# The inverse deviations of a two-layer graph kernel's norms: made by ScalarE in three Newton rounds instead of by GpSimd's power operation

## The chip, the cores and the metric

The kernel runs on one core of one Trainium2 chip. The metric is the device time of one execution in microseconds (us), the median of the runs. The engines are TensorE (PE in the profile; its weight loads are PEld), VectorE (DVE), ScalarE (ACT), GpSimd (POOL) and SyncE (SP).

## What is computed

Two graph layers over 1250 nodes of 512 features, joined by 21250 edges. Cut to what matters:

```
h = relu(norm(x));  x = x + h@wc + bias + mean over edges of (h@wn)[dst]          # first layer
h = relu(norm(x))                                                                # "h1"
agg = sum over edges of (h@rel_W[type] + rel_b[type])[src], / degree
x1 = norm(h + h@self_W + self_b + agg) * ln1_w + ln1_b                           # "x1"
f  = gelu(x1@W1 + b1) @ W2 + b2
x  = x + norm(x1 + f) * ln2_w + ln2_b                                            # "y"
```

Each `norm` needs, for every node, one number: (variance + 1e-5) to the power -1/2.

## The kernel before

**Tiling.** The nodes lie in 10 blocks of 125, one node a partition. The edges are sorted on the chip by their target block and cut into 92 pairs of 2 x 128 edges; block j is complete after pair number DONE[j] = 9, 18, 27, 36, 46, 55, 64, 73, 82, 92. Both layers are a loop over steps i, one pair a step: GpSimd gathers the rows of the pair's edges from a table in HBM by two indirect DMAs (`rows`, a ring of 10 slots, line 420), PE adds them by one-hot matrices into a PSUM bank (`pair`), and VectorE adds the bank to the accumulator of the pair's block (`ACC<-ACC,pair`, line 840, `add_pair`). PE may begin pair n only after VectorE has added pair n-2.

**What is laced in.** All engines run orders written out by hand, and each works through its own order strictly in turn. When a block is complete, its norm and its dense products are spread over the following steps. `slots_at(i, k)` are the blocks j with DONE[j] + k = i. In the first layer, for block j: at step DONE-1 VectorE makes mean and variance (`moments`, lines 848 to 853), at DONE+2 ScalarE makes `h1` (lines 581 and 583), at DONE+4 PE transposes it, and from DONE+6 PE makes five products of two steps each (`units_at`; `mm` banks, two of them). Each of four products leaves its bank in two parts, the high one by ScalarE (`msg_out`, line 593), then the low one by VectorE (line 1063), and then the bank is free again (`mm_free`). ScalarE also scales the sort's one-hots (`paid`, line 453) and sums squares of weights (`raw`, line 445). In the second layer VectorE makes the moments of `x1` at DONE-1, and PE makes x1@W1 for a group of two blocks in eight steps (`w1_at`, W1 steps below: 24 to 31, 42 to 49, 61 to 68, 79 to 86, then two groups of one block). Each product takes one round: PE (`mm<-xT,W_P`), ScalarE's gelu (`gl`, line 632, which frees the `mm` bank), ScalarE's high half (`GP`, line 637), VectorE's low half (`GP`, line 1156); there are two `mm` banks and two `gl` buffers, so gelu u waits for the low half u-2, and PE's product u waits for gelu u-2. The second norm (`y`) has its moments at the steps `out_at` = 38, 43, 56, 61, 75, 80, 93, 98, 102, 112 for blocks 0 to 9.

**The inverse deviation.** VectorE raises `var_ready` with the last operation of `moments`:

```
V.tensor_scalar(negmu, mean, -1.0, None, ALU.mult)
V.tensor_scalar(var, variance, EPS, None, ALU.add).then_inc(var_ready, 1)
```

GpSimd answers in the same order of norms, behind the gathers of the step LAG = 2 later than the moments, with one power operation of 125 x 1 elements (line 389), and raises `rstd_made`. Those who wait for it are ScalarE before `h1` (at DONE+2), VectorE before `x1` (line 1131, at DONE+2) and VectorE in `output` (line 1103, three steps behind the moments of `y`).

## Time and profile before

| | before |
|---|---|
| runs | 758.65, 761.4, 762.41 us; median 761.4 |
| profiled execution | 759.07 us, of which the span of the trace is 757.3 us |
| TensorE's mean granted clock | 0.915 of full speed |
| preparing and sorting, no gathers | 0 to 111 us |
| first layer's loop | 111 to 410 us, then 26 us to the second layer's first gather |
| second layer's loop | 436 to 717 us |
| tail behind the last pair | 717 to 757 us |

A row of the time line gives start and length in us, engine, line, operation and, in brackets, how long the engine had been idle before it and what ended that. "issue", "remote" and a name ending in q mean that the profile saw no instruction of another engine that ended the wait. The granted clock is a share of full speed, 1.00 being 2.4 GHz.

### The profile page before, as it was taken

What the parts mean: (1) busy time and instruction counts of PE and PEld (TensorE: products, weight loads), DVE (VectorE), ACT (ScalarE), POOL (GpSimd) and SP (SyncE); (2) the same over time, 40 slices, a digit from 0 to 9 for tenths busy, and PEclk for the clock granted to TensorE, in tenths of its full rate; (3) what the DMA queues carried; (4) which work ended last, traced back from release to release, by engine and by line L of the source; (5) the groups of instructions that cost most, each with busy time, mean ns of one, the idle gap of its engine ahead of it and who ended that gap; (6) DMA issues with size and microseconds to landing.
All of it is one profiled execution on the core that took longest, in us unless ns stands there. A gap on an engine that the chain in (4) does not pass through costs nothing.

```text
span 757.3 us, 10788 instructions
## 1 busy us (share of the span) xinstructions
PE 609.7 (81%) x3634; PEld 416.6 (55%) x3634; DVE 519.7 (69%) x976; ACT 246.2 (33%) x542; POOL 418.8 (55%) x421
## 2 busy tenths in 40 slices
PE   0379889859989998999999964666778977968884
PEld 0367666535656775676776522344546645646653
DVE  7998789996567777677776345472656766648574
ACT  4887543101563353333331201211301202203232
POOL 0400018887776676566670077786776777777111
PEclk9989999979999999999999956568989989989998
DMA  8334247665687687666762657756666666756301
GB/s 214 103 125 153 88 162 236 196 226 177 201 286 244 175 267 252 192 200 192 230 207 74 207 166 272 253 173 181 179 187 189 195 182 188 200 170 194 77 15 40
DMA packets 52099, 137.65 MB, mean 182 GB/s; under 512 B 9507, under 2 KB 9882, under 8 KB 52046
## 3 DMA queue, kind: packets, MB, share of 16 engines
q0 software_dynamic: 29440, 96.49, 43.0%
q1 hardware_dynamic: 22606, 40.49, 16.8%
q8 instruction: 29, 0.48, 0.2%
q14 instruction: 24, 0.20, 0.1%
HBM read 121.59 MB, written 15.36 MB: 181 GB/s over the span
## 4 chain that ended last, share of the span: by engine, by line
PE 48%; DVE 15%; issue 11%; ACT 8%; DMA 8%; another core or an unknown queue 4%; POOL 3%; DVEq 1%; SPq 1%; POOLq 0%; ACTq 0%
PE mm L1167 22%; PE pair L1167 16%; PE perm_ps L1167 9%; POOL rows L420 3%; DVE ACC L840 3%; DMA rows<-message_table,gidx 3%; ACT paid L453 2%; DMA XA<-in_x_dram 2%; DMA raw<-in_L_gnn_rel_W_dram 1%; ACT raw L445 1%; DMA rows<-beta_table,gidx 1%; DVE stats L850 1%; DVE msg_out L1063 1%; ACT H L472 1%
## 5 line engine op out<-in xcount | busy, mean ns | idle before, releaser
L420 POOL DMA_INDIRECT rows<-beta_table,gidx x184 | 197.6, 1074 | 155.5 <-DVEq L803 72.6
L1167 PE MATMUL pair<-rows,onehot 128*125 128x512 f16 x736 | 230.2, 431 | 58.2 <-issue 25.9
L420 POOL DMA_INDIRECT rows<-message_table,gidx x184 | 189.7, 1031 | 93.3 <-issue 44.2
L840 DVE TENSOR_TENSOR ACC<-ACC,pair 125x513 f32 x184 | 126.5, 687 | 136.6 <-PE pair L1167 81.0
L1167 PEld LDWEIGHTS pair<-rows,onehot 128*125 128x125 f16 x736 | 87.8, 151 | 109.3 <-issue 61.7
L1167 PE MATMUL mm<-REL_W,h1T 128*125 128x512 f16 x480 | 118.5, 385 | 6.9 <-DVE h1T L1055 3.6
L453 ACT ACTIVATE paid<-tileh,pay 125x96 f16<-125x96 f16 x240 | 67.9, 362 | 106.0 <-DVE tileh L783 76.4
L1167 PEld LDWEIGHTS mm<-REL_W,h1T 128*125 128x125 f16 x480 | 60.9, 137 | 41.8 <-issue 4.2
L1167 PE MATMUL perm_ps<-paid,plain 125*128 125x192 f16 x680 | 69.6, 261 | 14.3 <-ACT paid L453 11.0
L1167 PE MATMUL mm<-xT,W_P 128*128 128x250 f16 (+1 forms) x576 | 62.4, 259 | 18.5 <-ACT gl L632 15.7
L1167 PEld LDWEIGHTS pair<-ones,onehot 128*125 128x125 f16 x368 | 55.9, 152 | 36.5 <-issue 12.2
L1167 PEld LDWEIGHTS perm_ps<-paid,plain 125*128 125x128 f16 x680 | 62.1, 104 | 22.9 <-issue 12.5
L1167 PE MATMUL perm_ps<-W_P,GP 128*125 128x512 f16 x240 | 63.7, 408 | 10.6 <-issue 8.4
L1167 PE MATMUL pair<-ones,onehot 128*125 128x1 f16 x368 | 63.9, 174 | 0.9 <-issue 0.9
L1167 PEld LDWEIGHTS mm<-xT,W_P 128*128 128x128 f16 x576 | 47.9, 100 | 28.8 <-ACT gl L632 18.2
L632 ACT ACTIVATE gl<-mm,b_sb,K 128x250 f32<-128x250 f32 (+1 forms) x48 | 25.0, 521 | 108.8 <-PE mm L1167 34.3
L778 DVE TENSOR_TENSOR plain<-iota,row_rep 125x2048 f16<-125x2048 f16 (+1 forms) x44 | 52.2, 1186 | 2.3 <-PE perm_ps L1167 0.5
L389 POOL TENSOR_TENSOR norms_sb<-norms_sb,minus_half 125x1 f32<-125x1 f32 x30 | 20.2, 673 | 57.2 <-DVE norms_sb L853 56.7
L1063 DVE SCALAR_TENSOR_TENSOR msg_out<-mm,K,msg_out 125x512 f16<-125x512 f32 x40 | 29.9, 748 | 28.6 <-ACT msg_out L593 19.0
L1167 PEld LDWEIGHTS perm_ps<-W_P,GP 128*125 128x125 f16 x240 | 32.6, 147 | 28.5 <-issue 12.6
L593 ACT ACTIVATE msg_out<-mm,K 125x512 f16<-125x512 f32 x40 | 27.1, 678 | 56.1 <-PE mm L1167 24.9
L623 ACT ACTIVATE xT<-tr,K 128x500 f16<-128x500 f32 x10 | 6.7, 674 | 89.8 <-PE tr L1316 66.4
(195 smaller groups left out, 692.1 us busy)
## 6 DMA issues: line engine op xcount, KB each, us to landing
message_table<-msg_out SPq DMA_DIRECT2D x40, 224.0 KB
raw<-in_L_gnn_rel_W_dram SPq DMA_DIRECT2D x8, 1024.0 KB, 9.9
raw<-in_L_gnn_W_dram SPq DMA_DIRECT2D x8, 1024.0 KB
rows<-beta_table,gidx POOLq DMA_INDIRECT x184
rows<-message_table,gidx POOLq DMA_INDIRECT x184
XA<-in_x_dram SPq DMA_DIRECT2D x2, 1120.0 KB
beta_table<-beta_out SPq DMA_DIRECT2D x10, 224.0 KB
out_dram<-ob SPq DMA_DIRECT2D x10, 224.0 KB
```

The source lines that it names most:

```text
L389: nc.gpsimd.tensor_tensor(rstd[0:BR, s:s + 1], var[0:BR, s:s + 1], minus_half[0:BR, 0:1], ALU.pow).then_inc(rstd_made, 1)
L420: nc.gpsimd.indirect_dma_start(rows[:, n % RING, :], None, tables[l], bass.IndirectOffsetOnAxis(gidx[:, l, t:t + 1], 0)).then_inc(row_in[n ...
L445: return nc.scalar.activation(of, of, ACT.Square, accum_out=to)
L453: ins = nc.scalar.activation(paid[0:EP, n % 2, c, 1, :], tileh[0:EP, c, :], ACT.Copy, scale=pay2[:, l, col:col + 1])
L472: ins = nc.scalar.activation(H0[0:BR, b, :], XA[0:BR, b, :], ACT.Square, bias=lnsum[0:BR, 1, b:b + 1], accum_out=lnsum[0:BR, 2, b:b + 1])
L593: nc.scalar.activation(msg_out[0:BR, j % 2, m, 0:D], mm[u % 2][0:BR, :], ACT.Copy, scale=K[0:BR, K_REL + m:K_REL + m + 1]).then_inc(msg_hi ...
L632: nc.scalar.activation(gl[:, u % 2, 0:nodes], mm[u % 2][:, 0:nodes], ACT.Gelu, scale=K[:, K_PRE:K_PRE + 1], bias=b1_sb[:, f:f + 1]).then_i ...
L778: V.tensor_tensor(made(plain[0:EP, b, 0:cols, :]), numbers(PAIR), wide(row_rep, PAIR), ALU.is_equal)
L840: V.tensor_tensor(a, a, pair[n % 2][0:BR, 0:D + 1].unsqueeze(1), ALU.add).then_inc(added, 1)
L850: done(V.bn_stats(stats[0:BR, s, :], of))
L1063: V.scalar_tensor_tensor(out=msg_out[0:BR, j % 2, m, D:2 * D], in0=mm[u % 2][0:BR, :], scalar=K[0:BR, K_REL + m:K_REL + m + 1], in1=msg_ou ...
L1167: return nc.tensor.matmul(*a, **k)
```

## The change

VectorE's `moments` gets two more operations: it takes the bits of the variance, shifts them right by one, and subtracts from a constant, which gives a first guess of the inverse root; `var_ready` is now raised by the last of them. For 24 of the 30 norms ScalarE then makes the value by ten activations of 125 x 1 elements, each of which waits for the one before. GpSimd's power operation is left for the six norms whose moments come when its last gathers are out (block 9's `h1` and `x1`, and `y` of blocks 6 to 9). ScalarE does it in step DONE for `h1` and `x1`, and in the step behind the moments for `y`, each time ahead of the other work of that step that stands below it in the code.

```diff
+    LAST_GATHER = NP - LEAD
+    BY_POOL = [("h1", NB - 1)]
...
+            if s >= LAST_GATHER:
+                BY_POOL.append(("x1", j))
...
+            if s >= LAST_GATHER:
+                BY_POOL.append(("y", j))
...
@@ gpsimd
-            def inverse_std(s):
-                norms[0] += 1
-                pool.wait_ge(var_ready, norms[0])
-                nc.gpsimd.tensor_tensor(rstd[0:BR, s:s + 1], var[0:BR, s:s + 1], minus_half[0:BR, 0:1], ALU.pow
-                                        ).then_inc(rstd_made, 1)
+            def inverse_std(name, j, s):
+                if (name, j) in BY_POOL_AT:
+                    pool.wait_ge(var_ready, NORM_AT[name, j] + 1)
+                    nc.gpsimd.tensor_tensor(rstd[0:BR, s:s + 1], var[0:BR, s:s + 1], minus_half[0:BR, 0:1], ALU.pow
+                                            ).then_inc(rstd_pool, 1)
@@ scalar
+            def inverse_std(name, j, s):
+                if (name, j) in BY_ACT_AT:
+                    act.wait_ge(var_ready, NORM_AT[name, j] + 1)
+                    y = rstd[0:BR, s:s + 1]
+                    v, q, f = less_half[0:BR, s:s + 1], square[0:BR, s:s + 1], factor[0:BR, s:s + 1]
+                    done(nc.scalar.activation(v, var[0:BR, s:s + 1], ACT.Copy, scale=-0.5))
+                    for step in range(3):
+                        done(nc.scalar.activation(q, y, ACT.Copy, scale=y))
+                        done(nc.scalar.activation(f, q, ACT.Identity, scale=v, bias=one_half[0:BR, :]))
+                        ins = nc.scalar.activation(y, f, ACT.Copy, scale=y)
+                        if step < 2:
+                            done(ins)
+                    ins.then_inc(rstd_made, 1)
...
+                for j in slots_at(i, 0):
+                    inverse_std("h1", j, j % 2)
                 for j in slots_at(i, LAG):
-                    act.wait_ge(rstd_made, j + 1)
+                    rstd_wait(act, "h1", j)
...
+                for j in slots_at(i, 0):
+                    inverse_std("x1", j, j % 2)
+                for j in out_at(i - 1):
+                    inverse_std("y", j, 2 + j % 2)
                 for j in slots_at(i, TRANS + 1):
@@ vector, moments
-                V.tensor_scalar(var[0:BR, s:s + 1], mv[0:BR, s, 1:2], EPS, None, ALU.add).then_inc(var_ready, 1)
+                done(V.tensor_scalar(var[0:BR, s:s + 1], mv[0:BR, s, 1:2], EPS, None, ALU.add))
+                done(V.tensor_scalar(half_i[0:BR, s:s + 1], var[0:BR, s:s + 1].bitcast(i32), 1, None,
+                                     ALU.logical_shift_right))
+                V.tensor_scalar(rstd[0:BR, s:s + 1].bitcast(i32), half_i[0:BR, s:s + 1], -1.0, FIRST_GUESS, ALU.mult,
+                                ALU.add).then_inc(var_ready, 1)
```

`done` raises a semaphore with the instruction and waits for it before the next one.

The order of ScalarE in the second layer, in the W1 steps 62 to 65 of the third group, is this before:

```order
L632 ACTIVATE gl<-mm0,b1_sb,K 128x250
L637 ACTIVATE GP<-gl,K 128x250
L632 ACTIVATE gl<-mm1,b1_sb,K 128x250
L637 ACTIVATE GP<-gl,K 128x250
L632 ACTIVATE gl<-mm0,b1_sb,K 128x250
```

And this is the same place of the changed kernel (lines 467 to 471 are the ten activations, `newton_sb` their scratch; the second and third rounds repeat the three rows of the first):

```order
L670 ACTIVATE gl<-mm1,b1_sb,K 128x250
L675 ACTIVATE GP<-gl,K 128x250
L467 ACTIVATE newton_sb<-norms_sb 125x1
L469 ACTIVATE newton_sb<-norms_sb 125x1
L470 ACTIVATE newton_sb<-newton_sb,one_half 125x1
L471 ACTIVATE norms_sb<-newton_sb,norms_sb 125x1
...
L670 ACTIVATE gl<-mm0,b1_sb,K 128x250
L675 ACTIVATE GP<-gl,K 128x250
```

The ten activations of block 6's `x1` have come between the high half of one product and the gelu of the next.

The order of GpSimd from the last first-layer gathers to the first second-layer power operations, before:

```order
L420 DMA rows<-beta_table,gidx 128x1024 x8
L389 TENSOR_TENSOR norms_sb<-norms_sb,minus_half 125x1
L420 DMA rows<-message_table,gidx 128x1024 x30
L389 TENSOR_TENSOR norms_sb<-norms_sb,minus_half 125x1
L420 DMA rows<-message_table,gidx 128x1024 x18
```

And of the changed kernel, from the first gather of the first layer to the end:

```order
L438 DMA rows<-beta_table,gidx 128x1024 x184
L406 TENSOR_TENSOR norms_sb<-norms_sb,minus_half 125x1
L438 DMA rows<-message_table,gidx 128x1024 x184
L406 TENSOR_TENSOR norms_sb<-norms_sb,minus_half 125x1 x5
L143 UNCONDITIONAL_BRANCH
```

No power operation is left between two gathers of a layer; 9 have gone from the first layer and 15 from the second.

## Rows read from the trace of the kernel before

**Rows 1.** The page, busy time and share of each engine.

```profile
PE 609.7 (81%) x3634; PEld 416.6 (55%) x3634; DVE 519.7 (69%) x976; ACT 246.2 (33%) x542; POOL 418.8 (55%) x421
```

**Rows 2.** Two stretches: length; busy us (count) of PE, PEld, DVE, ACT, POOL; clock.

```profile
111.00:410.00 299.00, 277.07 (x1607) 185.96 (x1606) 224.18 (x395) 105.61 (x254) 203.34 (x193) 0.98 0.68 212
...
517.00:717.00 200.00, 160.09 (x986) 112.06 (x987) 123.80 (x247) 40.11 (x76) 135.18 (x141) 0.91 0.63 178
```

**Rows 3.** Waits of PE, 436 to 520 us: total, times, longest.

```profile
PE pair L1167 <- DMA rows<-message_table,gidx: 22.0, 13, 6.9
```

**Rows 4.** Waits of PE, 520 to 717 us.

```profile
PE mm L1167 <- ACT gl L632: 12.6, 6, 2.8
```

**Rows 5.** Waits of POOL over the whole span.

```profile
POOL norms_sb L389 <- DVE norms_sb L853: 56.7, 6, 15.1
POOL rows L420 <- PE pair L1167: 55.0, 70, 3.1
```

**Rows 6.** Time line of POOL around one power operation.

```profile
504.17 0.96 POOL L420 DMA_INDIRECT rows<-message_table,gidx  x1 [0.30 <-issue]
505.15 0.58 POOL L389 TENSOR_TENSOR norms_sb<-norms_sb,minus_half 125x1 f32<-125x1 f32 x1
505.91 1.48 POOL L420 DMA_INDIRECT rows<-message_table,gidx  x1 [0.18 <-issue]
```

**Rows 7.** Time line: two dependent small operations on VectorE, two on ScalarE.

```profile
303.38 0.17 DVE L864 TENSOR_SCALAR t_q<-t_f 128x4 int32<-128x4 int32 x1
303.59 0.17 DVE L865 TENSOR_SCALAR s_e<-t_q 128x4 int32<-128x4 int32 x1
...
310.09 0.28 ACT L581 ACTIVATE norms_sb<-norms_sb 125x1 f32<-125x1 f32 x1
310.40 0.81 ACT L583 ACTIVATE h<-ACC,norms_sb 125x512 f32<-125x512 f32 x1
```

**Rows 8.** Time line: moments of block 6's x1, and what follows.

```profile
638.24 0.14 DVE L853 TENSOR_SCALAR norms_sb<-mv 125x1 f32<-125x1 f32 x1
638.96 0.47 DVE L1156 SCALAR_TENSOR_TENSOR GP<-gl,K,GP 128x250 f16<-128x250 f32 x1
639.53 0.56 ACT L632 ACTIVATE gl<-mm,b_sb,K 128x250 f32<-128x250 f32 x1 [4.05 <-DVE GP L1156]
640.15 1.46 PE L1167 MATMUL mm<-xT,W_P 128*128 128x250 f16 x12 [2.75 <-ACT gl L632]
```

**Rows 9.** Time line: a slow product, then the gelu behind block 2's x1.

```profile
526.94 2.68 PE L1167 MATMUL mm<-xT,W_P 128*128 128x250 f16 x12 [1.94 <-ACT gl L632]
531.47 0.56 ACT L632 ACTIVATE gl<-mm,b_sb,K 128x250 f32<-128x250 f32 x1 [4.04 <-issue]
```

**Rows 10.** Time line: block 5's y, then the gelu behind block 8's x1.

```profile
686.50 0.56 ACT L632 ACTIVATE gl<-mm,b_sb,K 128x250 f32<-128x250 f32 x1 [2.37 <-PE mm L1167]
687.82 0.14 DVE L853 TENSOR_SCALAR norms_sb<-mv 125x1 f32<-125x1 f32 x1
689.49 1.45 PE L1167 MATMUL mm<-xT,W_P 128*128 128x250 f16 x12
693.46 0.56 ACT L632 ACTIVATE gl<-mm,b_sb,K 128x250 f32<-128x250 f32 x1 [5.86 <-DVE GP L1156]
```

**Rows 11.** Time line: first layer, ScalarE's queue behind block 2's moments.

```profile
214.67 0.61 ACT L574 ACTIVATE ACC<-zeros 125x514 f32<-125x514 f16 x1
217.60 0.67 ACT L593 ACTIVATE msg_out<-mm,K 125x512 f16<-125x512 f32 x1
218.31 0.75 DVE L1063 SCALAR_TENSOR_TENSOR msg_out<-mm,K,msg_out 125x512 f16<-125x512 f32 x1 [3.41 <-issue]
219.17 1.51 PE L1167 MATMUL mm<-REL_W,h1T 128*125 128x512 f16 x6 [0.45 <-DVEq L1068]
```

**Rows 12.** Time line: first layer, block 4's moments and what follows.

```profile
271.47 0.14 DVE L853 TENSOR_SCALAR norms_sb<-mv 125x1 f32<-125x1 f32 x1
271.53 0.67 ACT L593 ACTIVATE msg_out<-mm,K 125x512 f16<-125x512 f32 x1
```

More of the change, by code:

```diff
@@ L23, in build_gnn @@
     EPS = 1e-5
+    FIRST_GUESS = float(0x5f3759df)
     BR = 125
@@ L114, in build_gnn @@
             NORM_AT["x1", j] = len(NORM_AT)
+            if s >= LAST_GATHER:
+                BY_POOL.append(("x1", j))
         for j in out_at(s):
             NORM_AT["y", j] = len(NORM_AT)
+            if s >= LAST_GATHER:
+                BY_POOL.append(("y", j))
+    BY_ACT_AT = {name: n for n, name in enumerate(name for name in NORM_AT if name not in BY_POOL)}
+    BY_POOL_AT = {name: n for n, name in enumerate(BY_POOL)}
     TRU = {"rank0": 0, "scale_a": 1, "scale_b": 2, "rank1": 3}
@@ L249, in build_gnn @@
         minus_half = sb("minus_half", [P, 5])
+        half_i = sb("half_i", [P, 4], i32)
+        newton_sb = sb("newton_sb", [P, 3, 4])
+        less_half, square, factor = (newton_sb[:, n, :] for n in range(3))
+        one_half = sb("one_half", [P, 1])
         inv = sb("inv", [P, NB])
@@ L270, in build_gnn @@
         mean0, var0, pow0, rstd0 = (sem(n) for n in ("mean0", "var0", "pow0", "rstd0"))
-        var_ready, rstd_made = sem("var_ready"), sem("rstd_made")
+        var_ready, rstd_made, rstd_pool = sem("var_ready"), sem("rstd_made"), sem("rstd_pool")
         sums0 = sem("sums0")
@@ L297, in build_gnn, with rstd_wait @@
         stored = [sem(f"stored{s}") for s in range(2)]
+        def rstd_wait(engine, name, j):
+            if (name, j) in BY_POOL_AT:
+                engine.wait_ge(rstd_pool, BY_POOL_AT[name, j] + 1)
+            else:
+                engine.wait_ge(rstd_made, BY_ACT_AT[name, j] + 1)
         block = ctx.enter_context(nc.Block())
@@ L383, in _ @@
         def _(pool):
-            norms = [0]
-            def inverse_std(s):
-                norms[0] += 1
-                pool.wait_ge(var_ready, norms[0])
-                nc.gpsimd.tensor_tensor(rstd[0:BR, s:s + 1], var[0:BR, s:s + 1], minus_half[0:BR, 0:1], ALU.pow
-                                        ).then_inc(rstd_made, 1)
+            def inverse_std(name, j, s):
+                if (name, j) in BY_POOL_AT:
+                    pool.wait_ge(var_ready, NORM_AT[name, j] + 1)
+                    nc.gpsimd.tensor_tensor(rstd[0:BR, s:s + 1], var[0:BR, s:s + 1], minus_half[0:BR, 0:1], ALU.pow
+                                            ).then_inc(rstd_pool, 1)
             nc.gpsimd.iota(iota_f[:, :], [[1, P]], base=0, channel_multiplier=0, allow_small_or_imprecise_dtypes=True)
@@ L399, in _ @@
             nc.gpsimd.memset(minus_half[:, :], -0.5)
+            nc.gpsimd.memset(one_half[:, :], 1.5)
             nc.gpsimd.memset(tp[:, :], 0.0).then_inc(consts, 1)
@@ L429, in _ @@
                     for j in slots_at(i - LAG, -1):
-                        inverse_std(j % 2)
+                        inverse_std(("h1", "x1")[l], j, j % 2)
                     if l == 1:
                         for j in out_at(i - LAG):
-                            inverse_std(2 + j % 2)
+                            inverse_std("y", j, 2 + j % 2)
         @block.scalar
@@ L617, in _ @@
                     ins.then_inc(w_high, 1)
+                for j in slots_at(i, 0):
+                    inverse_std("x1", j, j % 2)
+                for j in out_at(i - 1):
+                    inverse_std("y", j, 2 + j % 2)
                 for j in slots_at(i, TRANS + 1):
@@ L1098, in output @@
                     dve.wait_ge(stored[j % 2], 32 * (j // 2))
-                dve.wait_ge(rstd_made, NORM_AT["y", j] + 1)
+                rstd_wait(dve, "y", j)
                 settle()
@@ L1128, in _ @@
                     v = xq[0:BR, j % 4, :]
-                    dve.wait_ge(rstd_made, NORM_AT["x1", j] + 1)
+                    rstd_wait(dve, "x1", j)
                     settle()
```

## Prediction, made before the changed kernel was run

> **What bounds the kernel now.** I read first the busy shares of the page [rows 1]: no engine is full, PE leads with 81%, and ScalarE is free two thirds of the time. So the question is which order of waits sets the end, stage by stage. The second view is the busy time by stretch [rows 2]. In the first layer's loop PE is busy 277.1 of 299 us at a granted clock of 0.98: what delays PE there moves the end. In the second layer's loop PE is busy 160.1 of 200 us, VectorE 123.8, GpSimd 135.2, ScalarE 40.1: nobody is full, the engines wait for each other in turn.
>
> The third view is the waits. PE waits for gathered rows 22.0 us in 13 waits between 436 and 520 us [rows 3], and from 520 us on no wait of PE is put down to a gather; there the longest named sum is PE waiting for the gelu, 12.6 us in 6 waits [rows 4]. GpSimd on its side waits 55.0 us in 70 waits for PE to give ring slots back, and its power operations wait for VectorE six times only [rows 5]; these six are the ones that stay on GpSimd. So the gathers run ahead of PE nearly everywhere, and the power operation, when its turn comes, never holds the gathers up by waiting.
>
> **What the change gives.** Between two gathers with a power operation between them pass 0.78 us (505.13 to 505.91), without one 0.30 us [rows 6]. So 24 of them removed give GpSimd 24 x 0.48 = 11.5 us. That is worth something only where PE waits for rows. Of the 24, nine lie in the first layer, where PE is nearly always busy, and two (the later at 505.2 us) in the stretch before 520 us where PE does wait; the other 13 lie behind it. I count one of the two, 0.5 us; bounds: 0, since slots come back late anyway, and 11.5.
>
> **What it costs on ScalarE.** An activation of 125 x 1 takes 0.28 us, and one that depends on it starts 0.31 us after its start [rows 7]. Ten in a row are 10 x 0.31 = 3.1 us, 24 times: 74 us in ScalarE's queue. ScalarE has that time; what counts is what stands behind them. They can't start before the first guess, which is 0.4 us later than the variance was (below). So from the end of the variance row to the end of the ten pass 3.5 us.
>
> The Trainium skill ("VectorE: DVE Perf Modes", the errata section) gives ScalarE 224 cycles plus one per element from SBUF at 1.2 GHz, 0.19 us here, as an estimate 1.9 us for ten; the row's 0.28 us is longer, and by the page the total below would be some 6 us less.
>
> *Second layer.* At the x1 moments of blocks 2, 4, 6 and 8 the W1 products of an earlier group are under way. Block 6 shows the pattern [rows 8]: the variance ends at 638.38, VectorE's low half follows at 638.96, it releases the gelu at 639.53, and PE, idle for 2.75 us, starts its product 0.62 us behind the gelu's start. In the new order the ten activations stand ahead of this very gelu, as the order in the section on the change shows. They end at 638.38 + 3.5 = 641.9; the gelu starts 2.4 us later, and PE, which already waits, too. The gelus at the other blocks stand the same way; the first is at 531.47, the last at 693.46 [rows 9, 10]. Four times 2.4 are 9.6 us. Nothing covers that, since the cover would have to be PE work, and PE is idle there.
>
> The y of blocks 1, 3 and 5 falls into W1 steps too. For block 5 the variance ends at 687.96, while the gelu that now stands behind the ten had started at 686.50 already; it moves to 687.96 + 3.5 = 691.5 and ends at 692.0. PE's product at 689.49, which needs that bank, moves by 2.5 us [rows 10]; and block 8's ten follow directly. For block 1 the same shift ends inside the stall that block 4's x1 makes two steps later, and for block 3 most of it inside waits that are there anyway; I take 0.4 for both. Together 2.9 (bounds 0 and 3 x 2.5 = 7.5). The other x1 and y norms in this layer meet a ScalarE that is idle for long.
>
> *First layer.* Here ScalarE's ten stand ahead of a high half of `msg_out`. For block 2 ScalarE's queue is already late: behind the clearing that ends at 215.28 everything moves by 3.1 us, the high half at 217.60 too, on which VectorE waited 3.41 us at 218.31, which in turn frees the bank for PE at 219.17 [rows 11]. PE is nearly full in this loop, so 3.1 us go to the end. For block 4 the high half started at 271.53, 0.08 us before the variance row's end and moves by 3.6 us [rows 12]; PE has two steps until it needs the bank, some 5 us less the low half, so I take 1. Block 3 is like it: 1. For blocks 5 to 8 the bank has that slack of two steps, and blocks 0 and 1 meet an idle ScalarE: 0. Together 5.1 (bounds 0 and 7 x 3.5 = 24.5, were there no slack at all).
>
> **What it costs on VectorE.** The variance operation was followed at once; now two more follow, each on the one before, at a pitch of 0.21 us [rows 7]: 0.4 us for each of 30 norms, 12 us. For the norms of the four x1 above it is in the 3.5 us. It is on the path where PE waits for an addition or in the tail behind the last pair (x1 of block 9, y of 8 and 9): I take five of them, 2.0 us (bounds 0 and 12).
>
> **The sum.** -0.5 + 9.6 + 2.9 + 5.1 + 2.0 = +19.1 us. Delays in such a chain don't all reach the end, since a later wait with another cause takes some of them in: I let a quarter of the 17.6 us on ScalarE go, a choice and no measurement, and come to 19.1 - 4.4 = +14.7. Against the profiled execution's 759.1 us that makes 773.8. The median of the runs is 2.3 us higher, and single runs spread over 3.8 us; I take 775.
>
> **The rivals.** Half a per cent, 3.8 us, is about what this measurement can tell from no change.
>
> *A. The forecast:* 768 to 781 us. Chance 0.55.
>
> *B. Everything arrives, and the clock adds to it.* The full sum gives 761.4 + 19.1 = 780.5. PE's longer pauses can bring more stretches at the lower clock: the product that follows a wait at 526.94 took 2.68 us against 1.46 at full clock [rows 8, 9]. Four more such stretches with, say, two products and their pairs each are 4 x 2.4 = 10 us: up to 791. For it speaks that the pauses sit where PE already paused. Chance 0.16, over 781 us.
>
> *C. Hidden.* ScalarE's ten fit into its idle time, the delayed gelus only eat waits that PE would have anyway, for instance those called "issue" or "remote", which no row explains. Then 761.4 within 3.8 us. For it speaks ScalarE's 40.1 busy us of 200; against it, that the four gelus are followed by PE within 0.62 us. Chance 0.13. Another 0.07 lies between this and A, 765 to 768 us, with the VectorE part and the first layer alone.
>
> *D. Faster.* GpSimd's queue paces the second layer in truth: its gathers follow each other at 0.95 + 0.30 = 1.25 us for long stretches, and the 15 power operations among them cost 15 x 0.48 = 7.2 us. Then 761.4 - 7.2 = 754. It decides where PE waits for rows behind 520 us; no wait there is put down to them [rows 4], and GpSimd waits for PE instead [rows 5]. Chance 0.09. The Trainium skill ("Perfetto Trace Analysis", Optimizing GPSIMD Operations) advises other engines where possible, as GpSimd is generally slower; by that rule this is the likely case. Here the trace disagrees: one operation of 0.58 us against ten of 0.28.
>
> **The numbers.** Faster is D, 0.09; same is C, 0.13; slower the rest, 0.78. The range of 8 in 10 leaves out D and most of what B has above its middle: 759 to 786 us.
>
> **What would show it.** In the changed profile: (1) 240 new small activations at about 0.28 us with a pitch of 0.31, 24 runs of some 3.1 us; a pitch of 0.2 would take a third off the ScalarE part. (2) PE waiting for the gelu rising from 12.6 us by about 10 to 13 between 520 us and the last pair, with the waits of 2.75 us grown to some 5. (3) In the first layer the wait of 3.41 us for block 2's high half near 6.5. (4) Two more operations of 0.15 to 0.17 us behind each variance. (5) No pause over 0.5 us between gathers that a norm makes, and GpSimd's waits for PE longer by what it saved. (6) The six power operations at the same places, waiting for VectorE as before. The prediction is wrong if PE's waits for the gelu don't grow, if the gelu had slack that I read as none, or if the unexplained waits change by more than the whole sum.

## The result and the profile after

The changed kernel takes 779.2 us (median of 10 runs), the kernel before 760.3 us beside it on the same chip: a ratio of 1.023, 95% interval 1.0194 to 1.0267, or +17.5 us (14.7 to 20.3). The profiled execution spans 778.8 us.

The page's first line after, busy time by engine (before: [rows 1]), then two stretches that answer to [rows 2], the loops of the first and of the second layer, with the same columns:

```profile
PE 614.0 (79%) x3634; PEld 418.2 (54%) x3634; DVE 529.4 (68%) x1036; ACT 319.5 (41%) x782; POOL 401.3 (52%) x398
```

```profile
111.00:422.00 311.00, 281.39 (x1608) 187.25 (x1607) 227.14 (x413) 132.64 (x344) 196.81 (x184) 0.97 0.65 203
532.00:735.00 203.00, 164.14 (x1010) 114.87 (x1009) 128.85 (x275) 80.64 (x207) 124.96 (x126) 0.89 0.61 173
```

ScalarE has 240 activations and 73.3 us more, VectorE 60 operations and 9.7 us more, GpSimd 17.5 us less (24 power operations less and one constant more). Over the whole span no engine is near full. What has grown is time in which PE waits. In the rows from the time line below, rows between those shown are left out.

One run of ten on ScalarE, with VectorE's part ahead of it, on the time line (start, duration, what; block 0's h1):

```profile
154.21 0.14 DVE L891 TENSOR_SCALAR norms_sb<-mv 125x1 f32<-125x1 f32 x1
154.39 0.15 DVE L892 TENSOR_SCALAR half_i<-norms_sb 125x1 int32<-125x1 int32 x1
154.58 0.15 DVE L894 TENSOR_SCALAR norms_sb<-half_i 125x1 int32<-125x1 int32 x1
154.76 0.20 ACT L467 ACTIVATE newton_sb<-norms_sb 125x1 f32<-125x1 f32 x1 [16.41 <-issue]
155.00 0.29 ACT L469 ACTIVATE newton_sb<-norms_sb 125x1 f32<-125x1 f32 x1
155.33 0.39 ACT L470 ACTIVATE newton_sb<-newton_sb,one_half 125x1 f32<-125x1 f32 x1
157.90 0.29 ACT L471 ACTIVATE norms_sb<-newton_sb,norms_sb 125x1 f32<-125x1 f32 x1
```

The ten last from 154.76 to 158.19, 3.43 us, and the guess comes 0.38 us later than the variance did. From the variance row's end to the end of the ten pass 3.84 us, where the prediction had 3.5: it took 0.28 us for each activation, while the one with both a scale and a bias from memory takes 0.39.

**First layer.** ScalarE's queue at block 2's moments, the place of [rows 11]:

```profile
215.53 0.61 ACT L606 ACTIVATE ACC<-zeros 125x514 f32<-125x514 f16 x1
216.05 0.18 ACT L467 ACTIVATE newton_sb<-norms_sb 125x1 f32<-125x1 f32 x1
219.17 0.29 ACT L471 ACTIVATE norms_sb<-newton_sb,norms_sb 125x1 f32<-125x1 f32 x1
219.37 1.89 ACT L477 ACTIVATE raw<-raw 128x2048 f32<-128x2048 f32 x1
221.78 0.67 ACT L627 ACTIVATE msg_out<-mm,K 125x512 f16<-125x512 f32 x1
222.48 0.75 DVE L1105 SCALAR_TENSOR_TENSOR msg_out<-mm,K,msg_out 125x512 f16<-125x512 f32 x1 [6.73 <-issue]
223.34 1.97 PE L1209 MATMUL mm<-REL_W,h1T 128*125 128x512 f16 x4 [3.76 <-DVEq L1110]
```

The ten stand behind the clearing and ahead of everything else. VectorE's wait for the high half grew from 3.41 to 6.73 us, and the wait of PE behind it from 0.45 to 3.76 us. Nothing catches it: +3.3 us for PE from ten activations that hold ScalarE's queue for 3.3 us (216.05 to 219.37).

The prediction gave block 4 (its place before is in [rows 12]) only 1 us:

```profile
277.57 0.14 DVE L891 TENSOR_SCALAR norms_sb<-mv 125x1 f32<-125x1 f32 x1
278.13 0.20 ACT L467 ACTIVATE newton_sb<-norms_sb 125x1 f32<-125x1 f32 x1 [0.41 <-issue]
281.46 0.67 ACT L627 ACTIVATE msg_out<-mm,K 125x512 f16<-125x512 f32 x1
282.16 0.75 DVE L1105 SCALAR_TENSOR_TENSOR msg_out<-mm,K,msg_out 125x512 f16<-125x512 f32 x1 [3.34 <-ACT msg_out L627]
283.02 1.51 PE L1209 MATMUL mm<-REL_W,h1T 128*125 128x512 f16 x6 [0.62 <-DVEq L1110]
287.08 0.69 DVE L878 TENSOR_TENSOR ACC<-ACC,pair 125x513 f32 x1 [0.30 <-issue]
287.87 0.62 PE L1209 MATMUL pair<-rows,onehot 128*125 128x512 f16 x2 [0.85 <-issue]
290.35 1.51 PE L1209 MATMUL mm<-SELF_W,h1T 128*125 128x512 f16 x6 [0.77 <-DVEq L1110]
```

PE's wait for its bank is only 0.62 us. But the rows behind it show what the prediction left out: VectorE, which waits 3.34 us for the high half, works in order too, and the additions of pairs stand behind it. PE's pair at 287.87 waits 0.85 us and starts 0.10 us behind the end of such an addition, and the next product waits another 0.77 us. At their places before, PE made none of these three waits.

**Second layer.** Waits of PE from 532 us to the last pair, answering to [rows 4] (total, times, longest):

```profile
PE mm L1209 <- ACT gl L670: 9.4, 4, 2.7
PE mm L1209 <- issue: 9.3, 3, 4.9
```

The waits put down to the gelu fell from 12.6 to 9.4 us, but the same kind of product now waits 9.3 us under the name "issue" (before, 0.6 us between 520 and 717). Together they went from 13.2 to 18.7 us. This sum doesn't show what ScalarE's activations cost: in the kernel of the experiments in which ScalarE makes no norm at all ("guess alone") it is 12.3 + 6.2 = 18.5 us. So single products have to be looked at. Block 3's y, made two steps ahead of block 6's x1, shows one:

```profile
645.96 0.14 DVE L891 TENSOR_SCALAR norms_sb<-mv 125x1 f32<-125x1 f32 x1
646.52 0.20 ACT L467 ACTIVATE newton_sb<-norms_sb 125x1 f32<-125x1 f32 x1 [7.05 <-issue]
649.85 0.54 ACT L670 ACTIVATE gl<-mm,b_sb,K 128x250 f32<-128x250 f32 x1
650.45 2.68 PE L1209 MATMUL mm<-xT,W_P 128*128 128x250 f16 x12 [2.73 <-issue]
```

The product starts 0.60 us behind the gelu's start (0.62 in [rows 8]), so it is the gelu that it waits for, whatever the name. The same product of the group, the third, started before at 629.98 without a pause. And its twelve matmuls take 2.68 us in place of 1.74: they run at the clock's lower level (granted clock 0.50 from 650.40 to 652.90). Then comes block 6's x1 itself, the place of [rows 8]:

```profile
651.97 0.14 DVE L891 TENSOR_SCALAR norms_sb<-mv 125x1 f32<-125x1 f32 x1
652.52 0.20 ACT L467 ACTIVATE newton_sb<-norms_sb 125x1 f32<-125x1 f32 x1 [0.55 <-issue]
655.85 0.54 ACT L670 ACTIVATE gl<-mm,b_sb,K 128x250 f32<-128x250 f32 x1
656.45 1.46 PE L1209 MATMUL mm<-xT,W_P 128*128 128x250 f16 x12
```

Here, where the prediction worked out its pattern and expected PE's pause to grow from 2.75 to some 5 us, PE doesn't pause at all. It is still busy with products and pairs that it had not got to behind the earlier pause when the gelu comes. From the start of the group's first product to that of its eighth pass 20.5 us (643.11 to 663.62), before 21.8 (625.51 to 647.32).

The pauses of PE, in us, at the products that stand behind the norms in question, in four profiled executions:

| product behind | before | guess alone | four x1 alone | changed |
|---|---|---|---|---|
| x1 of block 2 | 1.35 | 6.11 | 6.37 | 4.89 |
| x1 of block 4 | 2.83 | 2.73 | 5.18 | 1.70 |
| x1 of block 6 | 2.75 | 3.50 | 5.25 | 0 |
| x1 of block 8 | 2.22 | 3.19 | 5.31 | 2.35 |
| y of block 1 | 0 | 0 | 0 | 2.67 |
| y of block 3 | 0 | 0 | 0 | 2.73 |
| y of block 5 | 0 | 0 | 0 | 2.68 |

"Four x1 alone" leaves the y norms to GpSimd. There three of the four pauses are 1.8 to 2.5 us longer than with the guess alone, near the 2.4 us of the prediction. In the changed kernel the y norms make pauses of their own, and the pauses at the x1 behind them shrink.

**The gathers.** GpSimd's waits, answering to [rows 5]:

```profile
POOL rows L438 <- PE pair L1209: 94.2, 89, 4.5
POOL norms_sb L406 <- DVE norms_sb L894: 59.3, 6, 15.0
```

The time saved on power operations is spent waiting for slots: 94.2 us in place of 55.0.

### The profile page after: what moved, and what is told of

The parts are those of the page before. It is cut to its first block, busy times and chain, and to the rows that moved or that the text cites. A ratio compares the mean times of both kernels' runs of the same rounds, so it can differ in the third digit from the quotient of the medians.

```text
span 778.8 us, 11065 instructions
## 1 busy us (share of the span) xinstructions
PE 614.0 (79%) x3634; PEld 418.2 (54%) x3634; DVE 529.4 (68%) x1036; ACT 319.5 (41%) x782; POOL 401.3 (52%) x398
## 4 chain that ended last, share of the span: by engine, by line
PE 47%; DVE 16%; issue 14%; ACT 11%; DMA 6%; another core or an unknown queue 2%; POOL 2%; DVEq 1%; SPq 1%; POOLq 0%; ACTq 0%
PE mm L1209 22%; PE pair L1209 15%; PE perm_ps L1209 9%; DVE ACC L878 3%; ACT paid L485 3%; DMA rows<-message_table,gidx 2%; DMA XA<-in_x_dram 2%; POOL rows L438 2%; ACT raw L477 1%; DMA raw<-in_L_gnn_rel_W_dram 1%; DVE msg_out L1105 1%; ACT H L504 1%; ACT newton_sb L470 1%; DVE stats L888 1%
## 5 line engine op out<-in xcount | busy, mean ns | idle before, releaser
L438 POOL DMA_INDIRECT rows<-message_table,gidx x184 | 187.7, 1020 | 110.8 <-issue 45.3
L878 DVE TENSOR_TENSOR ACC<-ACC,pair 125x513 f32 x184 | 126.5, 687 | 126.2 <-PE pair L1209 73.3
L1209 PE MATMUL mm<-xT,W_P 128*128 128x250 f16 (+1 forms) x576 | 64.5, 265 | 30.8 <-ACT gl L670 13.2
L1209 PEld LDWEIGHTS perm_ps<-paid,plain 125*128 125x128 f16 x680 | 62.3, 104 | 24.3 <-issue 13.2
L1209 PE MATMUL perm_ps<-W_P,GP 128*125 128x512 f16 x240 | 65.3, 416 | 7.1 <-DVEq L1132 7.1
L467 ACT ACTIVATE newton_sb<-norms_sb 125x1 f32<-125x1 f32 x24 | 4.8, 201 | 122.0 <-issue 92.8
L406 POOL TENSOR_TENSOR norms_sb<-norms_sb,minus_half 125x1 f32<-125x1 f32 x6 | 5.5, 919 | 59.3 <-DVE norms_sb L894 59.3
```

Of the source, the lines that this page charges most:

```text
L438: nc.gpsimd.indirect_dma_start(rows[:, n % RING, :], None, tables[l], bass.IndirectOffsetOnAxis(gidx[:, l, t:t + 1], 0)).then_inc(row_in[n ...
L878: V.tensor_tensor(a, a, pair[n % 2][0:BR, 0:D + 1].unsqueeze(1), ALU.add).then_inc(added, 1)
L1209: return nc.tensor.matmul(*a, **k)
```

## Where the time went, stretch by stretch

The table is worked out from the traces: the start of the first matmul of a pair's rows, pair by pair (pairs are counted 0 to 91 in each layer). It gives the difference of each profiled execution to that of before, in us. The kernels are those of the experiments below.

| kernel | start to pair 10 | pairs 10 to 91 | between layers | second layer's pairs | behind the last pair | span |
|---|---|---|---|---|---|---|
| before | 151.15 | 256.71 | 32.80 | 274.54 | 42.08 | 757.3 |
| changed | +0.3 | +12.0 | +0.4 | +5.7 | +3.2 | +21.6 |
| guess alone | +8.7 | -0.6 | +0.4 | +0.8 | +3.1 | +12.4 |
| guess twice | +1.1 | +5.7 | +0.8 | +1.4 | +3.0 | +12.1 |
| control | +1.1 | +2.0 | +0.2 | +0.1 | 0.0 | +3.4 |
| no iteration | +2.5 | +1.7 | +0.4 | +0.6 | +3.2 | +8.3 |
| first layer alone | +0.4 | +11.9 | +0.4 | +0.8 | +3.2 | +16.7 |
| second layer alone | +2.1 | +3.4 | +0.5 | +6.0 | +1.5 | +13.4 |
| four x1 alone | +4.9 | +0.7 | +0.5 | +6.7 | +3.2 | +15.9 |
| behind the step | +0.8 | +12.2 | +0.4 | +7.2 | +3.2 | +23.7 |
| one round | -2.0 | +4.2 | +0.5 | +1.1 | +1.5 | +5.4 |
| six rounds | +0.1 | +35.1 | +0.4 | +29.5 | +3.1 | +68.3 |
| ScalarE alone | 0.0 | +7.8 | 0.0 | +0.9 | 0.0 | +8.6 |
| idle places only | +7.3 | -3.5 | 0.0 | +1.0 | 0.0 | +5.0 |

The first columns scatter. The start was up to 8.7 us late in single executions, ahead of the first norm; a late start is partly won back by pair 28 (2.3 to 2.9 us in the three latest). So a single span doesn't measure a difference of a few microseconds, and the medians below decide on sizes. The last two columns are quiet, and tell the kernels apart by themselves. So does the end of the first layer: over pairs 60 to 91 the control and idle places only lie 0.1 us over before, and it is 0.8 in the four kernels with the guess where GpSimd makes h1 or nobody iterates, 2.1 with the guess made twice, and 3.1 in all three kernels in which ScalarE makes h1 in three rounds.

## The experiments

Each was timed against the kernel before on the same chip (medians there 762.1, 767.0 and 761.5 us on the three chips used). The differences are the ratio less one, times that median. On the chip of the 767.0 us ran one round, six rounds, behind the step and ScalarE alone. The trace of before, at 759.1 us, is from a faster one: up to some 6 us of these four kernels' differences in the table above can be the chip's. The ratios and the differences here don't have this flaw.

| kernel | median us | ratio, 95% | us over before |
|---|---|---|---|
| control | 762.3 | 1.0018, 0.9989 to 1.0047 | +1.4 (-0.8 to 3.6) |
| guess alone | 768.6 | 1.0091, 1.0064 to 1.0118 | +6.9 (4.9 to 9.0) |
| guess twice | 770.9 | 1.0130, 1.0085 to 1.0176 | +9.9 (6.5 to 13.4) |
| no iteration | 767.0 | 1.0066, 1.0038 to 1.0094 | +5.0 (2.9 to 7.2) |
| first layer alone | 776.7 | 1.0194, 1.0161 to 1.0227 | +14.8 (12.3 to 17.3) |
| second layer alone | 772.3 | 1.0136, 1.0088 to 1.0183 | +10.4 (6.7 to 13.9) |
| four x1 alone | 774.9 | 1.0170, 1.0120 to 1.0220 | +12.9 (9.1 to 16.8) |
| one round | 770.3 | 1.0043, 1.0015 to 1.0072 | +3.3 (1.2 to 5.5) |
| six rounds | 826.5 | 1.0784, 1.0747 to 1.0821 | +60.1 (57.3 to 63.0) |
| behind the step | 779.9 | 1.0157, 1.0115 to 1.0200 | +12.0 (8.8 to 15.3) |
| ScalarE alone | 770.8 | 1.0063, 1.0037 to 1.0089 | +4.8 (2.8 to 6.8) |
| idle places only | 762.6 | 1.0009, 0.9980 to 1.0037 | +0.7 (-1.5 to 2.8) |

**Guess alone.** All powers on GpSimd again, VectorE's two operations kept:

```diff
+    BY_POOL = list(NORM_AT)
     BY_ACT_AT = {name: n for n, name in enumerate(name for name in NORM_AT if name not in BY_POOL)}
```

> VectorE makes the first guess behind every variance as in the changed kernel, but all 30 powers stay on GpSimd and overwrite it; ScalarE makes none. The queue theory (the cost is that ScalarE's ten activations stand ahead of gelus and high halves) expects only VectorE's 0.4 us where it is on the path: +2 to +4 us over the kernel before. The rival that VectorE's two more operations for each norm are the larger cost expects +8 to +12 us, 30 times 0.4.

Measured +6.9 us (4.9 to 9.0): above what my theory allowed. The median lies a little under the rival's range, the interval reaches into it. The prediction had 2.0 for it.

**First layer alone, second layer alone, four x1 alone.** The same line with other lists, VectorE's guess everywhere:

```diff
+    BY_POOL = [name for name in NORM_AT if name[0] != 'h1' or name in BY_POOL]
```

> As the changed kernel, but GpSimd makes the inverse deviations of all x1 and y; ScalarE only those of h1 of blocks 0 to 8. The traces of before and of the changed kernel lie 11.6 us further apart at the end of the first layer than at its start. If that is the first layer's own cost and lasts to the end, this kernel takes +11 to +15 us over before (11.6, and up to 3 for VectorE's operations behind it). The rival, that a delay of the first layer is taken in by the second layer's waits, expects +3 to +8.

```diff
+    BY_POOL = [name for name in NORM_AT if name[0] == 'h1' or name in BY_POOL]
```

> As the changed kernel, but GpSimd makes the inverse deviations of all h1; ScalarE only those of x1 and y that it makes in the changed kernel (15). By the traces the second layer's loop and the tail add 5.7 + 3.1 us, with VectorE's part in the first layer 1 to 2 more: +8 to +11 us over before. The prediction on record gave the second layer's ScalarE part alone 12.5 and VectorE 2.0: +12 to +15. If the parts add up, this one and the one with the first layer alone, less the one with the guess alone, come to the changed kernel's +18.

Measured +14.8 and +10.4 us. The first lies in the range of the first expectation, so the second layer's waits don't take in the first layer's delay; the second lies in the range read from the traces, and its interval reaches into that of the prediction. Together, less the guess alone, they make 14.8 + 10.4 - 6.9 = +18.3 us; the changed kernel has +17.5. Within an uncertainty of some 5 us the parts add up. ScalarE's part is 14.8 - 6.9 = 7.9 us in the first layer and 10.4 - 6.9 = 3.5 us in the second, each uncertain by some 3 to 4 us.

```diff
+    BY_POOL = [name for name in NORM_AT if name not in [("x1", j) for j in (2, 4, 6, 8)]]
```

> As the kernel with the guess alone, but the x1 of blocks 2, 4, 6 and 8 on ScalarE, the four for which the prediction on record counted 2.4 us each. If each holds up its gelu and PE by 2.4 us: 9.6 us above the kernel with the guess alone, +13 to +17 over before. If they cost what the whole second layer's ScalarE part was worth by the kernel with the second layer alone (3.5 us for 15 norms): +6 to +10 over before.

Measured +12.9 us, 6.0 above the guess alone, between the two expectations; the intervals exclude neither. The table of stretches says more: in the second layer's pairs this kernel lies 6.7 us over before, as far as the three kernels with all 15 norms (5.7, 6.0, 7.2), while the kernels in which ScalarE makes no norm there, or makes them in one or two rounds, or only at idle places, lie 0.1 to 1.4 over it. So four norms of 15 are enough for the whole of the second layer's part, and the other eleven add nothing to it that these traces show. Block 4's x1 in this kernel, on the time line:

```profile
591.72 0.14 DVE L892 TENSOR_SCALAR norms_sb<-mv 125x1 f32<-125x1 f32 x1
592.28 0.20 ACT L468 ACTIVATE newton_sb<-norms_sb 125x1 f32<-125x1 f32 x1 [3.56 <-issue]
595.61 0.54 ACT L671 ACTIVATE gl<-mm,b_sb,K 128x250 f32<-128x250 f32 x1
596.20 2.68 PE L1210 MATMUL mm<-xT,W_P 128*128 128x250 f16 x12 [5.18 <-ACT gl L671]
```

Here PE's pause is the 5 us that the prediction named (2.73 with the guess alone), and the product behind it runs at half the clock (granted clock 0.50 from 596.20 to 598.50).

**No iteration.** ScalarE's activations left out, readers wait for the guess:

```diff
-                engine.wait_ge(rstd_made, BY_ACT_AT[name, j] + 1)
+                engine.wait_ge(var_ready, NORM_AT[name, j] + 1)
-                if (name, j) in BY_ACT_AT:
+                if False:
```

> As the changed kernel, but ScalarE's iteration is left out: for the 24 norms the first guess stands as the inverse deviation, and its readers wait for VectorE's guess. It leaves out Newton's three rounds. GpSimd is as free as in the changed kernel and ScalarE as free as before. The queue theory: 0 to +4 us over before, as the kernel with the guess alone, since the gathers wait for PE anyway. The rival that GpSimd's queue paces the kernel: 24 times 0.48 us come back, 5 to 11 us less than the kernel with the guess alone, so -8 to -2 against before.

Measured +5.0 us, against +6.9 for the guess alone: the 24 powers taken off GpSimd give 1.9 us by the medians, with an uncertainty of 3 us that reaches zero. The rival (GpSimd's queue paces the kernel) is out: it wanted -8 to -2.

**One round, six rounds.** The length of the run on ScalarE changed, its places kept (four and 19 activations in place of ten). The edit for one round; for six the two numbers are 6 and 5:

```diff
-                    for step in range(3):
+                    for step in range(1):
-                        if step < 2:
+                        if step < 0:
```

> As the changed kernel with one round of Newton's iteration for each norm: it leaves out the second and the third. Four activations, 1.4 us in place of 3.4. If ScalarE's part goes by the time that the activations take: 5.0 + 12.5 x 4/10 = +10 us over before (8 to 12). If what costs is that ScalarE's queue now waits for VectorE's variance at all, ahead of work that had passed it, the part hardly shrinks: +14 to +17. If there is slack that the first microsecond or two don't use up: +5 to +7.

> As the changed kernel with six rounds for each norm: 19 activations, 6.5 us in place of 3.4. By the time of the activations: 5.0 + 12.5 x 19/10 = +29 us over before (25 to 33). If the wait for the variance is the cost: +18 to +22. If there is slack that a longer run breaks: above +35, since 24 runs get 3.1 us longer each, 74 us, and more of them then hold up PE.

Measured +3.3 and +60.1 us; with none (+5.0) and three (+17.5) that is a line that bends. A run of four lasts 1.3 us, of ten 3.4, of 19 some 6.6. The first 1.3 us cost nothing that can be measured, the next 2.1 some 13 us over the 24 norms, the next 3.2 another 43. Six rounds met the expectation of slack that a longer run breaks. The median of one round lies under the +5 to +7 that slack was given, and near it; the two other expectations (+8 to +12 and +14 to +17) are out. At a place that has no slack the line is straight. The product behind block 2's high half, in the kernel with one round and in the one with six (with three it waits 3.76 us, shown above, and before 0.45):

```profile
219.14 1.51 PE L1209 MATMUL mm<-REL_W,h1T 128*125 128x512 f16 x6 [1.62 <-DVEq L1110]
```

```profile
227.40 2.82 PE L1209 MATMUL mm<-REL_W,h1T 128*125 128x512 f16 x6 [6.99 <-DVEq L1110]
```

The waits are 0.45, 1.62, 3.76 and 6.99 us for runs of 0, 1.3, 3.4 and 6.6: each activation added there arrives at PE whole. That the sum bends because more places use up their slack fits this; the places weren't counted.

**Behind the step.** The same ten, moved in ScalarE's order behind the step's `msg_out` and sorting scales, or behind its gelu and high half:

```diff
                 if i in SORT_OF:
                     seg_scales(1, SORT_OF[i])
+                for j in slots_at(i, 0):
+                    inverse_std("h1", j, j % 2)
...
                     nc.scalar.activation(GP[:, g % 2, 0, f, 0:nodes], gl[:, u % 2, 0:nodes], ACT.Copy,
                                          scale=K[:, K_G:K_G + 1]).then_inc(g_high, 1)
+                for j in slots_at(i, 0):
+                    inverse_std("x1", j, j % 2)
+                for j in out_at(i - 1):
+                    inverse_std("y", j, 2 + j % 2)
```

> The same work as in the changed kernel; in ScalarE's order the ten activations of a norm stand at the end of their step, behind the high half of msg_out and the sorting scales in the first layer, behind the gelu and its high half in the second. The queue theory: most of the 12.5 us that lie between the changed kernel (+17.5) and the one without the iteration (+5.0) goes away; the work of the next step is still held up where the variance comes late, so +5 to +11 us over before. The rival, that the later inverse deviation itself holds up its readers (or that the third of ScalarE's time that is now used slows the rest): no gain from the order, +15 to +20.

Measured +12.0 us (8.8 to 15.3). The median lies between the two expectations and the interval reaches into both, and into that of the changed kernel: as a total it decides nothing. In the profiled execution neither layer gained (+12.2 and +7.2, the changed kernel +12.0 and +5.7; the chip can have a part in it). Within the first layer the order does save something behind block 4 (0.8 us over pairs 46 to 60, the changed kernel 3.1), but 4.6 us are lost over pairs 24 to 26, and 4.5 in the kernel "ScalarE alone", which has the same order; that place wasn't followed further. The time line at block 2, where the order saves nothing, shows why:

```profile
216.31 2.23 ACT L485 ACTIVATE paid<-tileh,pay 125x96 f16<-125x96 f16 x8 [6.50 <-issue]
218.97 0.19 ACT L467 ACTIVATE newton_sb<-norms_sb 125x1 f32<-125x1 f32 x1
222.08 0.29 ACT L471 ACTIVATE norms_sb<-newton_sb,norms_sb 125x1 f32<-125x1 f32 x1
222.28 1.89 ACT L477 ACTIVATE raw<-raw 128x2048 f32<-128x2048 f32 x1
224.69 0.67 ACT L625 ACTIVATE msg_out<-mm,K 125x512 f16<-125x512 f32 x1
```

ScalarE's queue is late at this place, by the scales of a sort that itself waited. In a late queue it doesn't matter whether the ten stand ahead of this step's work or behind it: they stand ahead of the next `msg_out` in either case. In the second layer it is alike: behind this step's gelu they stand ahead of the next one's.

**ScalarE alone.** As the last one, with the first guess made by ScalarE from the variance's bits, nothing new on VectorE, and two rounds in place of three:

```diff
+                    done(nc.scalar.activation(y.bitcast(i32), var[0:BR, s:s + 1].bitcast(i32), ACT.Identity, scale=-0.5,
+                                              bias=first_guess[0:BR, :]))
-                    for step in range(3):
+                    for step in range(2):
```

> The ten activations stand behind the step's other work, as in the kernel with that order, and two things are less: ScalarE also makes the first guess, from the variance's bits, in one activation that replaces VectorE's two operations, and it makes two rounds of the iteration in place of three. Eight activations for a norm, nothing more on VectorE, 24 powers fewer on GpSimd. If VectorE's two operations are worth the 5 to 7 us that the kernel with the guess alone shows, and the order takes ScalarE's part away: -2 to +3 us against before. If the guess alone was slower for another reason (a difference between programs that has no place in the work): +5 to +10.

Measured +4.8 us (2.8 to 6.8), between the two expectations. Behind the last pair it loses nothing (0.0), so that part of the loss was VectorE's; what it loses in its trace lies in the first layer's pairs (+7.8).

**Control and guess twice.** The guess taken out of "guess alone", and made a second time:

```diff
-                done(V.tensor_scalar(half_i[0:BR, s:s + 1], var[0:BR, s:s + 1].bitcast(i32), 1, None, ALU.logical_shift_right))
-                V.tensor_scalar(rstd[0:BR, s:s + 1].bitcast(i32), half_i[0:BR, s:s + 1], -1.0, FIRST_GUESS, ALU.mult, ALU.add)
```

> As the kernel with the guess alone, without the guess: all 30 powers on GpSimd, nothing more on VectorE or ScalarE; what is left of the change is one more constant and the name of a semaphore. If the work that was added is the cost: 0 against before (-1.5 to +1.5). If the +6.9 us of the kernel with the guess alone are an offset of the program (its start was up to 8.7 us late in the profile, ahead of any norm): +3 to +6.

> As the kernel with the guess alone, with VectorE's two operations made twice: four dependent small operations more behind each variance, 0.8 us, all powers on GpSimd. If VectorE's operations are what cost the +6.9 us of the kernel with the guess alone, the second pair costs as much again or more: +11 to +16 us over before. If those 6.9 are mostly an offset that is there once: +6 to +9. By the working on record (2.0 us a pair): +4.

The fence is the control's edit. Measured +1.4 (no change within the uncertainty) and +9.9 us. So the +6.9 us of the guess alone come with VectorE's two operations and aren't an offset of the program, though the control's interval just reaches the +3 that an offset was given. The two pairs of operations cost 8.5 us over the control, 4.3 a pair; the first pair alone 5.5. For the double guess the median lies between +6 to +9 (an offset that is there once) and +11 to +16 (twice the cost), and the interval reaches into both. Where single stretches are quiet, the second pair costs about as much as the first: 0.8 and 2.1 us over pairs 60 to 91 of the first layer, and 1.5 and 3.0 behind the last pair, below.

**Idle places only.** ScalarE makes h1 of block 0, x1 of blocks 0, 1, 3, 5, 7 and y of block 0, where nothing stood behind it, with its own guess and two rounds; the rest is GpSimd's:

```diff
+    BY_SCALAR = [("h1", 0)] + [("x1", j) for j in (0, 1, 3, 5, 7)] + [("y", 0)]
+    BY_POOL = [name for name in NORM_AT if name not in BY_SCALAR]
```

> ScalarE makes the inverse deviations only where it was idle and nothing stood behind it: h1 of block 0, x1 of blocks 0, 1, 3, 5 and 7, y of block 0, with the first guess made by ScalarE too and two rounds in place of three (eight activations each); the other 23 powers stay on GpSimd and VectorE has nothing more. If GpSimd's time between gathers is worth anything to PE, this shows it: -3 to -0.5 us against before. If it is covered everywhere: -0.5 to +1. If even these seven hold up work: above +1.

Measured +0.7 us (-1.5 to 2.8): no difference. The cost is gone, and there is no gain to put in its place. No version beats the kernel before.

## VectorE's 0.4 us and the clock

Behind the last pair the stretch takes 42.1 us before, the same in the three kernels without VectorE's guess, 1.5 us more in two kernels with it and 3.0 to 3.2 more in the others. VectorE's rows and the last products of PE show both steps. After:

```profile
760.52 0.14 DVE L891 TENSOR_SCALAR norms_sb<-mv 125x1 f32<-125x1 f32 x1
760.96 0.74 DVE L1135 SCALAR_TENSOR_TENSOR xq<-xq,mv,LN2W 125x512 f32<-125x512 f32 x1
762.57 1.39 PE L1209 MATMUL mm<-xT,W_P 128*128 128x125 f16 x12 [1.95 <-ACT gl L670]
763.76 6.49 PE L1209 MATMUL perm_ps<-W_P,GP 128*125 128x512 f16 x24
```

Before:

```profile
741.38 0.14 DVE L853 TENSOR_SCALAR norms_sb<-mv 125x1 f32<-125x1 f32 x1
741.44 0.74 DVE L1093 SCALAR_TENSOR_TENSOR xq<-xq,mv,LN2W 125x512 f32<-125x512 f32 x1
743.05 0.83 PE L1167 MATMUL mm<-xT,W_P 128*128 128x125 f16 x12 [1.57 <-ACT gl L632]
743.73 5.35 PE L1167 MATMUL perm_ps<-W_P,GP 128*125 128x512 f16 x24
```

VectorE's next operation starts 0.38 us later behind the variance (0.44 in place of 0.06). Four of these, one for each of four norms, arrive at the end: 1.5 us. The other 1.6 to 1.7 us are the clock. PE waits for a gelu in both kernels, 1.57 us before and 1.95 after. Behind the longer wait its twelve products take 1.39 us in place of 0.83, and of the 24 behind them the first five take 0.63 us each and the sixth 0.47, where before each takes 0.38. From the end of the wait to the end of the 24 pass 7.68 us, before 6.03. The granted clock of the stretch is 0.87 (the last number but two of the row below), and was 1.00 in the 5 us around the same products before:

```profile
759.00:764.00 5.00, 3.05 (x42) 2.81 (x40) 3.77 (x12) 2.46 (x6) 0.98 (x1) 0.87 0.00 0
```

The longer wait isn't always followed by slow products. In the kernel with the second layer alone it is the same 1.95 us, and with the guess made twice it is longer still, and both run on at full clock:

```profile
756.07 0.84 PE L1210 MATMUL mm<-xT,W_P 128*128 128x125 f16 x12 [1.95 <-ACT gl L671]
```

```profile
754.35 0.83 PE L1214 MATMUL mm<-xT,W_P 128*128 128x125 f16 x12 [2.32 <-ACT gl L671]
```

Slow products followed in seven of the ten profiled executions with a wait of 1.94 us or more (not in these two and not with one round), and in none of the four with 1.57. So the second layer alone and one round show the 1.5 us by themselves, and the 3.0 us of the double guess are twice that, without a part of the clock.

## The prediction against the runs, point by point

The side was right (+17.5 us measured; the working says +14.7, the forecast of 775 us is +13.6 over its median), and so was the mechanism in kind: ten activations stand ahead of a gelu or a high half, and PE waits. The time 779.2 lies in the range of forecast A, near its upper end. The places and the sizes of the terms were off, in both directions.

- **GpSimd, -0.5:** nothing speaks against it. 24 powers fewer are worth 1.9 us by the medians, uncertain by 3 (no iteration against guess alone), and idle places only gains nothing. The rival that GpSimd's queue paces the second layer is refuted. The Trainium skill's advice to prefer other engines ("Perfetto Trace Analysis", Optimizing GPSIMD Operations) doesn't hold for a short operation that its queue has room for.
- **Ten activations, 3.1 us:** 3.43 measured; from the variance to the end of the ten 3.84 in place of 3.5. The Trainium skill's 1.9 us, worked out from "VectorE: DVE Perf Modes" as an estimate, is far under it: only the activation with its scale in the instruction comes near the page's 0.19 us (0.20), those with operands from memory take 0.29 and 0.39.
- **First layer, 5.1:** under-sized. Measured 7.9 us by the medians, uncertain by 3; in the traces the pairs 10 to 91 take 12 us more where ScalarE makes h1 in three rounds (three kernels), and -3.5 to +5.7 where GpSimd makes all or all but one of the h1 or ScalarE makes one round or none. Block 2 came as forecast (3.3 for 3.1; VectorE's wait 6.73 for "near 6.5"). By the pairs behind them blocks 3 and 4 cost some 1.5 and 3 us, where the prediction had 1 each, and blocks 6 to 8 together 2.3 (3.1 less VectorE's 0.8), where it had 0. Block 1, with 0 too, cost 1.1 to 2.0, which is won back soon after. The prediction followed only the bank that the high half frees, and forgot that VectorE itself stands still, with additions behind it that PE's other bank waits for.
- **Second layer, 9.6 + 2.9:** over-sized, and the term that missed most. The pairs take some 5 us more in all, not 12.5 (with the quarter let go, 9.4); the medians say 3.5 for all 15 norms and 6.0 for the four x1, each uncertain by 4. With the four x1 alone three of the four pauses do grow by about the 2.4 us that each was given. In the changed kernel they don't: the y of blocks 1, 3 and 5 make pauses of 2.7 us each, of which the prediction priced only block 5's fully (2.5), and at the x1 behind them PE then waits 1.70, 0 and 2.35 us. The step that failed is that nothing covers an x1's delay: the cover is PE's own work, put off by the pause before, as the row at 656.45 shows.
- **VectorE, 2.0:** under-sized: 5.5 us over the control by the medians, 4.3 a pair by the double one, uncertain by some 3. Shown in place are 0.8 us over pairs 60 to 91 of the first layer, 1.5 us behind the last pair, and 1.7 more there where the clock drops. Where the rest lies isn't settled.
- **The clock, rival B:** partly right. It wasn't the likeliest, but slow products follow some of the longer pauses (2.68 us at 596.20 and 650.45, the tail's 1.7 us) and not others (2.67 and 2.68 us in the changed kernel, behind the y of blocks 1 and 5, with 1.46 us for the product). Their sum wasn't measured apart.
- **What would show it:** (1) yes, at a longer pitch. (2) By name no (12.6 to 9.4 us); with "issue" the sum grows by 5.5, under the 10 to 13 forecast, and it does so with the guess alone too, so it shows nothing. Single pauses grown to 5 us are seen in the kernel with the four x1. (3) yes. (4) yes, 0.15 us each. (5) yes; GpSimd's waits for PE grew by 39 us, far more than the 11.5 saved, since the loops are longer too. (6) yes, six waits, 59.3 us.

So the total came out near by luck: an over-sized term (second layer) and two under-sized ones (first layer, VectorE) nearly cancel.

Open: why the start of single executions is up to 8.7 us late; the waits named "remote" in the second layer; where the rest of VectorE's part lies; and at which products of the second layer the changed kernel loses its 5 us, since the pauses of the table above don't add up to them.

## What to carry to other kernels

A chain of small operations on an engine that is two thirds idle costs nothing until it is longer than the slack of what stands behind it. Beyond that it costs up to its full length at each such place, less what the work put off by an earlier pause covers: find the places, not the idle share. When a queue already runs late, moving the work behind its neighbour in the same step gains nothing. Follow a late result through every in-order engine that waits for it, since what stands behind the waiting instruction there is late too.

## What the runs showed of the hardware

- A dependent activation of 125 x 1 on ScalarE takes 0.20 us with a scale written into the instruction, 0.29 with a scale from memory, 0.39 with scale and bias from memory; the next starts 0.03 to 0.04 us behind its end. On VectorE such an operation takes 0.15 us at a pitch of 0.18 to 0.19.
- A pause of PE that is a few tenths of a microsecond longer can be followed by products at the lower clock, where the same pause before was not: 1.57 us grown to 1.95 brought 1.7 us of slower products. It was so in seven of ten profiled executions with the longer pause; in another of them even 2.32 us brought none.
- The name of a wait can change while its cause doesn't: the product behind block 6's x1 waited for the gelu under "ACT gl" in the trace of before and under "issue" in that of the four x1. The distance of the product's start to the gelu's start (0.62 and 0.60 us) tells it.
